# Attention with weighted sums in 32-row groups, and the next tile's first projections ahead of them

## The diff under test

The weighted sums use the 32 x 32 blocks without zeros around them: each is a product over 32 partitions, at one of four partition offsets (`sub`), and each offset writes a PSUM bank of its own. `ps_o` has four banks and holds four heads, so the sums go in two halves of four heads; projections keep three banks instead of four. The first two projections of the next tile (real input, q and k of the first block) come one before each half. VectorE spreads and transposes the weights of all heads in one instruction each; it splits the next tile's real input between the subtraction of the maximum and the normalisation, and the imaginary one after the transpose. The zeroing of `spread_t` is gone. The last tile stands outside the loop.

```diff
+        BANKS = 3
-        spread = sb("spread", [P, HEADS // 2, SETS, N, GR])
-        spread_t = sb("spread_t", [P, 2, 2, SETS, SUBS, TOKENS])
+        spread = sb("spread", [P, HEADS, SETS, N, GR])
+        spread_t = sb("spread_t", [P, HEADS, SETS, TOKENS])
...
-        banks = ctx.enter_context(nc.psum_tensor("banks", [P, 4, HALF], F32))
-        ps_x = ctx.enter_context(nc.psum_tensor("ps_x", [P, 4, HALF], F32))
-        ps_scores = ps_x[:, 0, 0:SETS * 2 * TOKENS]
-        ps_o = [ps_x[:, 2, :], ps_x[:, 3, :]]
+        banks = ctx.enter_context(nc.psum_tensor("banks", [P, BANKS, HALF], F32))
+        scores_bank = ctx.enter_context(nc.psum_tensor("scores_bank", [P, HALF], F32))
+        ps_scores = scores_bank[:, 0:SETS * 2 * TOKENS]
+        ps_o = ctx.enter_context(nc.psum_tensor("ps_o", [P, SUBS, HEADS // 2, N, SETS, GR], F32))
...
-            def weigh(tile, h):
-                if h == 0:
+            def weigh(tile, half):
+                if half == 0:
                     pe.wait_ge(bank_read, BANKS + FILLS * (tile + 1))
-                if h % 2 == 0:
-                    pe.wait_ge(turned, 1 + HEADS // 2 * tile + h // 2 + 1)
-                pe.wait_ge(o_out, HEADS * tile + h + 1)
-                for g in range(SETS):
-                    last = pe.matmul(ps_o[h % 2][:, g * P:(g + 1) * P],
-                                     v_sb[:, g, h, :, :].rearrange("p c d -> p (c d)"),
-                                     spread_t[:, h // 2 % 2, h % 2, g, :, :].rearrange("p u x -> p (u x)"),
-                                     start=True, stop=True)
+                    pe.wait_ge(turned, tile + 2)
+                pe.wait_ge(o_out, HEADS // 2 * (2 * tile + half + 1))
+                for h in range(half * HEADS // 2, (half + 1) * HEADS // 2):
+                    for at in range(SETS):
+                        for sub in range(SUBS):
+                            here = slice(sub * TOKENS, (sub + 1) * TOKENS)
+                            last = pe.matmul(ps_o[:, sub, h % (HEADS // 2), :, at, :],
+                                             v_sb[here, at, h, :, :].rearrange("p c d -> p (c d)"),
+                                             spread_t[here, h, at, :], start=True, stop=True)
                 last.then_inc(o_done, 1)
 
+            def begin(tile, m):
+                if m == 0:
+                    pe.wait_ge(s_split, 2 * tile + 1)
+                pe.wait_ge(mat_split, m + 1)
+                project(tile, 0, m)
...
-                for h in range(HEADS):
-                    weigh(tile, h)
+                for half in range(2):
+                    if more:
+                        begin(tile + 1, half)
+                    weigh(tile, half)
+
+            for m in range(2):
+                begin(0, m)
+            with pe.Fori(0, ROW_TILES - 1) as tile:
+                attend(tile, True)
+            attend(ROW_TILES - 1, False)
...
-                act.wait_ge(o_done, 4 + HEADS * tile + h + 1)
+                act.wait_ge(o_done, 2 + 2 * tile + h // (HEADS // 2) + 1)
                 act.wait_ge(o_stored[h % OUTS], 16 * (HEADS // OUTS * tile + h // OUTS + 1))
-                act.activation(o_sb[:, h % OUTS, :, :].rearrange("p n (g b) -> p g n b", b=GR),
-                               ps_o[h % 2].rearrange("p (g n b) -> p g n b", n=N, b=GR), ACT.Identity,
-                               bias=v_bias[:, h:h + 1]).then_inc(o_out, 1)
...
+                act.activation(o_sb[:, h % OUTS, :, :].rearrange("p n (s u b) -> p (n s) u b", u=SUBS, b=GR),
+                               ps_o[:, :, h % (HEADS // 2), :, :, :].rearrange("p u n s b -> p (n s) u b"),
+                               ACT.Identity, bias=v_bias[:, h:h + 1]).then_inc(o_out, 1)
...
+                for half in range(2):
+                    if more:
+                        read_qk(tile + 1, 0, half)
+                    for h in range(half * HEADS // 2, (half + 1) * HEADS // 2):
+                        read_o(tile, h)
...
+            def turn(tile):
+
+                dve.wait_ge(spread_done, tile + 1)
+                dve.wait_ge(o_done, 2 * tile + 2)
+                dve.transpose(spread_t[:].rearrange("p h s x -> p (h s x)"),
+                              spread[:].rearrange("p h s m b -> p (h s m b)")).then_inc(turned, 1)
+
+            def attend(tile, more):
                 for h in range(HEADS):
                     keep_own_row(tile, h)
-                softmax(tile)
-                for half in range(2):
-                    spread_weights(tile, half)
-                    for pair in range(2 * half, 2 * half + 2):
-                        turn(tile, pair)
+                magnitudes(tile)
+                less_maximum(tile)
+                if more:
+                    split_s(tile + 1, 0)
+                weights(tile)
+                turn(tile)
+                if more:
+                    split_s(tile + 1, 1)
```

More of the change, by code:

```diff
@@ L474, in sem @@
             return ctx.enter_context(nc.semaphore(name))
+        BANKS = 3
         wts = [sb("qkv_hi", [P, 6, DK, D], F32R), sb("qkv_lo", [P, 6, DK, D], F32R)]
         s_stage = [sb(f"s{c}_stage", [P, DK, N, P]) for c in "ri"]
-        s = [[sb(f"s{c}_{part}", [P, DK, SETS, P], F32R) for part in ("hi", "lo")] for c in "ri"]
+        s = [[sb(f"s{c}_{part}", [P, DK, GROUPS, TOKENS], F32R) for part in ("hi", "lo")] for c in "ri"]
         q_cat = sb("q_cat", [P, 2, 2, GROUPS, TOKENS])
@@ L531, in attention_phase @@
         block = ctx.enter_context(nc.Block())
-        BANKS = 4
         QK_PLACES = 2 * 2
@@ L570, in store_o @@
                 for h in range(HEADS):
-                    sp.wait_ge(o_out, 2 + HEADS * tile + h + 1)
+                    sp.wait_ge(o_out, HEADS // 2 + HEADS * tile + h + 1)
                     sp.dma_start(scr["o"][tile, h], o_sb[:, h % OUTS, :, :].rearrange("p n b -> p (n b)")) \
@@ L587, in _ @@
             pool.memset(ident[:], 0.0).then_inc(consts_set, 1)
-            pool.memset(spread_t[:], 0.0).then_inc(consts_set, 1)
-            pool.wait_ge(consts_set, 3)
+            pool.wait_ge(consts_set, 2)
             pool.affine_select(out=ident[:], in_=ident[:], compare_op=ALU.not_equal, fill=1.0,
@@ L599, in _ @@
             pool.wait_ge(gathered, 16 * N * ROW_TILES)
-        CONSTS = 4
+        CONSTS = 3
         @block.tensor
@@ L616, in project @@
                 fill_bank(tile, 4 * et + m,
-                          [(wts[wp][:, m, k, et * P:(et + 1) * P], s[c][sp_][:, k, :, :])
+                          [(wts[wp][:, m, k, et * P:(et + 1) * P],
+                            s[c][sp_][:, k, :, :].rearrange("p g x -> p (g x)"))
                            for k in range(DK) for wp, sp_ in PARTS])
@@ L622, in values @@
                 fill_bank(tile, 4 * DK + SETS * c + g,
-                          [(s[c][sp_][:, k, g, :], wts[wp][:, 4 + c, k, :])
+                          [(s[c][sp_][:, k, SUBS * g:SUBS * (g + 1), :].rearrange("p u x -> p (u x)"),
+                            wts[wp][:, 4 + c, k, :])
                            for k in range(DK) for wp, sp_ in PARTS])
@@ L630, in score @@
                 pe.wait_ge(scores_masked, HEADS * tile + h + 1)
[L631 to L635, removed]
-                                     start=True, stop=True)
+                for at in range(SETS):
+                    for sub in range(SUBS):
+                        g = SUBS * at + sub
+                        last = pe.matmul(ps_scores[sub * TOKENS:(sub + 1) * TOKENS,
+                                                   at * 2 * TOKENS:(at + 1) * 2 * TOKENS],
+                                         q_cat[:, et % 2, a, g, :], k_both[:, et % 2, a, :, g, :],
+                                         start=True, stop=True)
@@ L637, in score @@
                 last.then_inc(scores_done, 1)
-            def weigh(tile, h):
-                if h == 0:
+            def weigh(tile, half):
+                if half == 0:
                     pe.wait_ge(bank_read, BANKS + FILLS * (tile + 1))
-                if h % 2 == 0:
-                    pe.wait_ge(turned, 1 + HEADS // 2 * tile + h // 2 + 1)
-                pe.wait_ge(o_out, HEADS * tile + h + 1)
-                for g in range(SETS):
-                    last = pe.matmul(ps_o[h % 2][:, g * P:(g + 1) * P],
-                                     v_sb[:, g, h, :, :].rearrange("p c d -> p (c d)"),
-                                     spread_t[:, h // 2 % 2, h % 2, g, :, :].rearrange("p u x -> p (u x)"),
-                                     start=True, stop=True)
-                last.then_inc(o_done, 1)
+                    pe.wait_ge(turned, tile + 2)
+                pe.wait_ge(o_out, HEADS // 2 * (2 * tile + half + 1))
+                for h in range(half * HEADS // 2, (half + 1) * HEADS // 2):
+                    for at in range(SETS):
+                        for sub in range(SUBS):
+                            here = slice(sub * TOKENS, (sub + 1) * TOKENS)
```

(80 more changed lines are left out.)

## The program it belongs to

```python
ar = einsum('bhnd,bhmd->bhnm', qr, kr) + einsum('bhnd,bhmd->bhnm', qi, ki)
ai = einsum('bhnd,bhmd->bhnm', qi, kr) - einsum('bhnd,bhmd->bhnm', qr, ki)
mag = sqrt(ar ** 2 + ai ** 2 + 1e-08) * HD ** (-0.5)
w = softmax(mag, axis=-1)
out_r = einsum('bhnm,bhmd->bhnd', w, vr)
out_i = einsum('bhnm,bhmd->bhnd', w, vi)
```

## Baseline

| | us |
|---|---|
| median of 3 runs | 3081.3 (3075.66 to 3084.3) |
| the profiled execution | 3080.22, span 3078.4 |
| TensorE matmul busy | 2854.0 (93%) |
| VectorE busy | 1189.2 (39%) |
| ScalarE busy | 918.0 (30%) |
| attention, from first to last product | from 1535.5 to about 2210 of the span |

### Its profile

One profiled execution on the slowest core, in us unless ns is written; L12 is line 12 of the kernel. 1 busy time (PEld: TensorE's weight loads), 2 busy tenths in 40 slices (PEclk: granted clock), 3 DMA queues, 4 the chain that ended last, 5 costly groups with the idle time before them and its releaser, 6 DMA issues. The chain is left out here.

```text
span 3078.4 us, 37724 instructions
## 1 busy us (share of the span) xinstructions
PE 2854.0 (93%) x14416; PEld 2322.2 (75%) x14416; DVE 1189.2 (39%) x1195; ACT 918.0 (30%) x1247; POOL 904.4 (29%) x629
## 2 busy tenths in 40 slices
PE   8999999999999999999789999999699898995597
PEld 6888878788888888888567777777588686774475
DVE  4323346533422103000122333333355288789516
ACT  2000011100312102000065655555332154545423
POOL 5555546665455545444430000000031000000010
PEclk9999999999999999999899999999899999998798
DMA  5222234422534324222321111110299655453200
GB/s 185 75 69 75 68 106 141 166 85 68 181 134 169 131 97 159 75 68 75 106 64 55 55 55 55 55 55 27 80 308 303 238 197 184 171 196 118 75 7 28
DMA packets 145271, 350.63 MB, mean 114 GB/s; under 512 B 14642, under 2 KB 51506, under 8 KB 131507
## 3 DMA queue, kind: packets, MB, share of 16 engines
q1 hardware_dynamic: 122882, 255.48, 26.0%
q10 hardware_dynamic: 19008, 85.99, 7.0%
q0 software_dynamic: 3328, 8.46, 0.8%
HBM read 242.92 MB, written 108.01 MB: 114 GB/s over the span
## 5 line engine op out<-in xcount | busy, mean ns | idle before, releaser
L220 PE MATMUL ps<-mov_hi,w_hi 128*128 128x512 f32 x2176 | 674.7, 391 | 19.5 <-DVE mov_lo L354 12.9
L220 PE MATMUL ps<-mov_hi,w_lo 128*128 128x512 f32 x2176 | 671.6, 390 | 0.0
L220 PE MATMUL ps<-mov_lo,w_hi 128*128 128x512 f32 x2176 | 671.4, 390 | 0.0
L196 POOL TENSOR_TENSOR w_hi<-w_stage,zeros 128x512 fp32r<-128x512 f32 x272 | 381.6, 1403 | 667.7 <-PE ps L220 504.4
L220 PEld LDWEIGHTS ps<-mov_hi,w_hi 128*128 128x128 f32 x2176 | 408.9, 188 | 109.8 <-issue 12.6
L220 PEld LDWEIGHTS ps<-mov_lo,w_hi 128*128 128x128 f32 x2176 | 409.5, 188 | 85.5
L220 PEld LDWEIGHTS ps<-mov_hi,w_lo 128*128 128x128 f32 x2176 | 409.3, 188 | 85.4
L199 POOL TENSOR_TENSOR w_lo<-w_stage,w_hi 128x512 fp32r<-128x512 f32 x272 | 425.1, 1563 | 21.3
L270 ACT ACTIVATE out_sb<-ps,bias_cols 128x1024 f32<-128x1024 f32 x68 | 76.0, 1118 | 1083.5 <-PE ps L220 1083.4
L1256 PE MATMUL ri_banks<-int_hi,a_parts 128*128 128x512 f32 x1024 | 331.6, 403 | 36.8 <-DMA a_parts<-attn_scratch 22.0
L881 POOL DMA_DIRECT2D int_stage<-in_int_w x16 | 10.7, 667 | 875.7 <-DVE o_lo L996 662.1
(11 more groups left out here) (227 smaller groups left out, 3983.3 us busy)
## 6 DMA issues: line engine op xcount, KB each, us to landing
w_stage<-in_w_enc SPq DMA_DIRECT2D x272, 256.0 KB, 3.0
a_parts<-attn_scratch SPq DMA_DIRECT2D x64, 1024.0 KB, 5.3
u_scratch<-out_sb ACTq DMA_DIRECT2D x68, 512.0 KB, 2.6
attn_scratch<-attn_sb ACTq DMA_DIRECT2D x32, 1024.0 KB, 6.6
load_sb<-u_scratch SPq DMA_DIRECT2D x32, 512.0 KB, 5.3
h_scratch<-load_sb ACTq DMA_DIRECT2D x32, 512.0 KB, 5.0
load_sb<-h_scratch SPq DMA_DIRECT2D x32, 512.0 KB, 4.7
o_scratch<-o_sb SPq DMA_DIRECT2D x64, 256.0 KB, 2.0
```

What stands on the lines that cost most here:

```text
L196: pool.tensor_tensor(w[0][:, q, :], w_stage[:, q, :], zeros[:], ALU.add) \
L220: last = pe.matmul(ps[:, j, half * HALF:(half + 1) * HALF], w[wp][:, q, kk * P:(kk + 1) * P], mov[mp][:, k, half * HALF:(half + 1) * HALF] ...
```

## On the chip

Slower: a run takes 0.73% more time than it did.

The changed kernel takes 3103.5 us (median; 3098.99 to 3105.71) against 3081.0 us before: ratio 1.0073, 95% interval 1.0055 to 1.0091. It is slower by 22.6 us.

What follows compares the result with a forecast made beforehand. TensorE, nearly always busy, was taken to set the pace. Removing 2.6 us of waits a tile, near 21 us over eight, less about 3 us at the start and 2 at the end, nets about 15: 3066 us, range 3046 to 3112.

Steps and rivals of the forecast that it cites:

- weight loads that run two at a time: Weighted sums on TensorE: row groups overlap only in pairs, kernel ends near 3107 us; slower as a whole had chance 0.30.
- The step that failed: TensorE's loop over tiles: the prediction names no cost for the jump back or for a larger loop body.
- The price of the sums: Weighted sums on TensorE: four row groups overlap, 27 ns a load, 7 us a tile, about 8 with group changes.
- strongest counter-case: Weighted sums: row groups load one after another, 28 us instead of 8.2 a tile, near 3220 us; slower overall 0.30.
- The waits: TensorE between two tiles: idle 0.87 and 1.75 us vanish, giving back 2.6 us a tile, near 21 us over eight.
- the sums leave the clock alone: TensorE's 32-row weighted sums: the prediction prices them without naming any change of clock.
- the prediction added 2 us: End of the attention: four ScalarE reads of 0.69 us follow the last sums, 2 us more.
- the prediction added 3 us at the start: Start, three banks instead of four: TensorE stops a projection earlier, where it already waits 7.72 us for ScalarE; about 3 us.

## Afterwards

### Why the prediction was wrong

The prediction was 15 us faster, 3066 us; the kernel is 22.6 us slower (1.0073, interval 1.0055 to 1.0091). That 3103.5 us lies inside the stated range, 3046 to 3112, is luck: the only case of the prediction near that time, 3107 us, was weight loads that run two at a time, and they did not.

**The main cause is TensorE's own loop.** The 32-row sums raised its body from 608 to 800 matmuls per tile, and after each of the six jumps back TensorE now stands 3.7 to 4.1 us while no engine keeps it waiting, 23.0 us in all. With the loop written out and nothing else touched the kernel took 3081.2 us instead of 3103.5: 22.3 us, nearly all of the 22.6 us lost. The kernel before, with two tiles in each pass, got holes of 3.3 to 3.5 us at its three jumps back, nowhere else, and took 3090.9 us. The new order with the old sums, a body of 608 matmuls, had no hole. The step that failed is that the prediction counted what the engines do and never asked how many instructions the loop holds, so that it put the jump back at nothing. The profile of the kernel before shows its side of it: within the attention, from 1640 to 2100 us, the instruction queue moved no packet; after the change it moved 48, one of them in each hole, begun 0.3 us after the end of the sums and 1.7 to 2.0 us long. What fills the rest of a hole is not shown.

The Trainium skill, page "Runtime: NRT & Kernel Launch", section "Instruction fetch mechanics", says that a taken branch whose target lies outside the current two-page window makes the engine fetch that page by DMA before it goes on. The traces agree: holes only at jumps back, each with an instruction packet in it, and none where TensorE runs on into the last tile. On the size, the same section of the Trainium skill has "only 2 cache lines", of 256 instructions each, and room for 2048 instructions on TensorE. Neither is the border seen here. The old loop, 608 matmuls and as many loads, is larger than the first, and it jumped back with no hole and no packet (its wait of 1.75 us was ended by VectorE, and with the new order it had none); the changed one, 800 and 800, is below the second by this count and stalled. The measurement decides.

**The price of the sums was right.** The prediction took the four row groups to load their weights side by side, 27 ns a load and 7 us a tile, 8 with the changes of group. Measured: 128 loads in 3.66 us, each 187 ns long, so (3.66 - 0.187) / 127 = 27 ns apart, and 7.5 us a tile. Its strongest counter-case, loads one after another and 3220 us, did not come. No run put the sums into one row group, so the overlap is read from this spacing alone. "TensorE: Matmul & The Clock Gate" of the Trainium skill, section "Part 3: Packing small matmuls — row/col tiling", says that a weight load overlaps running products only when their row groups differ; the trace agrees that loads on different row groups overlap, with these 27 ns.

**The waits were right.** TensorE's two waits of each tile, 0.87 us for ScalarE's read of v and 1.75 us for the split of the next input, vanished between the tiles, and an undisturbed tile of the written-out kernel takes 79.58 us against 82.84 (the prediction said 82.3). The new order alone, with the old sums, took 3060.9 us, 19.8 us less than before. The prediction gave 2.6 us in each of eight tiles, 21 us; as the last tile has no next input, it should have been 8 x 0.87 + 7 x 1.75 = 19.2.

**A second step failed: that the sums leave the clock alone**, which the prediction took for granted. Behind a half of 32-row sums the granted clock falls to 0.50, although TensorE has not paused. In the written-out kernel this hits four of the eight tiles, 84.35 - 79.58 = 4.8 us each, about 19 us in all, and cancels what the order gains; that kernel is level with the one before (0.9998, 0.9988 to 1.0008). With three quarters of the sums left out from the second tile on, the clock stayed at 1.00 and the tiles were 74.3 us long, all alike. With 128-row sums at the same places it stayed at 1.00 too. Why only every other tile is hit stays open. With neither the jumps nor these falls the kernel would take about 3081.2 - 19 = 3062 us, an estimate, close to the 3066 forecast.

**At the end a term was missing, at the start one was too large.** For the last tile the prediction added 2 us, because more of ScalarE's reads follow the last sums. That came: the wait between the sums and the output projection grew from 23.22 to 25.35 us. But the stretch from the last tile's first sum to the output projection became 7.3 us longer, as the second half of the sums waits 2.54 us for the first to be read and then runs at half clock, 7.05 instead of 3.77 us. For the projections' fourth bank, which the sums took over, the prediction added 3 us at the start; the wait there for ScalarE's first read grew from 7.72 to 8.89 us, by 1.2.

So the sums in 32-row groups save 80.02 - 79.58 = 0.4 us in an undisturbed tile over the old ones in the same order, and cost far more through the loop and the clock: 3060.9 us without them, 3103.5 us with them.

### What to carry to other kernels

When a change makes many small instructions of few large ones inside a hardware loop, count the instructions of the loop body as well as their time; look for "issue" waits at the jump back and for packets of the instruction queue while the loop runs (written out, the kernel moved 80 in all and had no such hole, so their count alone says little), and write the loop out once to see what the jump costs. Price a hole with the slow stretch behind it: here about 4 us of hole and 2 us of half clock (tiles of 85.4 to 85.6 us against 79.58). Where a change has two parts, look at each alone; here the order gave 19.8 us, and the 32-row sums, with the longer loop and the low clock that they bring, lost more than twice that.

### What the runs showed of the hardware that was not expected

- A jump back cost TensorE 3.3 to 4.1 us with bodies of 800 and of 1216 matmuls, and showed no such hole with 608. Where between 608 and 800 it begins was not measured. With 608 the instruction queue moved nothing from 1640 to 2100 us, with 800 48 packets, and 35 when the loop was written out.
- The granted clock fell from 1.00 to 0.50 with TensorE busy without a gap, in some tiles, behind 3.77 us of products on 32 rows that each multiply 32 columns; behind 8.20 us of products on 128 rows and 128 columns, in the kernel before, it did not. Behind stretches of 1.09 us of the 32-row products it did not either.
- At half clock the same 128 instructions took 7.05 us instead of 3.77.
- Transposing all heads' weights in one instruction on VectorE took 1.25 us, where 16 instructions on 32 partitions each took 0.435 us, 7.0 us together.
